# Down weights and the second shared half cast to bf16 in DRAM, in a fused attention and mixture-of-experts kernel

**Profiler page.** The page is one execution under the profiler, slowest core; times in us unless marked ns, Lnnn a source line. Parts: engine busy times, 40 slices in busy tenths (PEclk is TensorE's granted clock), DMA queues, the critical chain, the costliest instruction groups (busy, mean ns, idle before and its releaser), DMA issues.

```text
span 5051.7 us, 90576 instructions; the slowest of 8 cores (4936.9 to 5051.7 us)
## 1 busy us (share of the span) xinstructions
PE 4385.0 (87%) x35061; PEld 3299.1 (65%) x35258; DVE 1564.4 (31%) x4258; ACT 1070.6 (21%) x1939; POOL 757.0 (15%) x794
## 2 busy tenths in 40 slices
PE   1799999998799798989899899999985778778777
PEld 1577777766577575767677676767764556556555
DVE  3677777664000000000000000000002445445445
ACT  1344344431122121212122121212210011011011
POOL 0000000000222222222222222222210000000000
PEclk6899999999899899999999999999997889889888
DMA  9322333323717464191914555551156442442442
GB/s 168 93 87 81 89 101 101 101 85 75 148 45 140 98 126 101 56 168 54 180 51 100 132 110 130 114 128 50 39 110 146 158 156 105 158 159 103 156 159 101
DMA packets 174081, 563.18 MB, mean 111 GB/s; under 512 B 80992, under 2 KB 81248, under 8 KB 133984
## 3 DMA queue, kind: packets, MB, share of 16 engines
q0 software_dynamic: 113760, 290.78, 29.3%
q1 hardware_dynamic: 59904, 266.59, 13.9%
HBM read 1627.68 MB, written 199.23 MB: 362 GB/s over the span
## 4 chain that ended last, share of the span: by engine, by line
PE 68%; DMA 12%; DVE 11%; another core or an unknown queue 4%; issue 4%; DVEq 1%; ACT 1%; POOL 0%; SPq 0%; ACTq 0%; POOLq 0%
PE ps L288 46%; PE ps L311 19%; DMA fx<-x_d 5%; DMA xr<-xn_d,tix 3%; PE ps L336 2%; DVE st L652 2%; DMA out<-fy 1%; DVE fy L906 1%; DMA xb<-x 1%; DMA yr_d<-ys 1%; DVE fy L926 1%; DVE st L908 1%; DMA frb<-yr_d,rpo 1%; DVE xb L647 1%
## 5 line engine op out<-in xcount | busy, mean ns | idle before, releaser
L288 PE MATMUL ps<-xT,wgu 128*128 128x256 bf16 x24992 | 2816.9, 275 | 303.9 <-DVE act L576 259.5
L288 PEld LDWEIGHTS ps<-xT,wgu 128*128 128x128 bf16 x24992 | 2453.6, 99 | 634.0 <-issue 321.1
L311 PE MATMUL ps<-wdn,act 128*128 128x512 bf16 x6051 | 1382.7, 382 | 31.0 <-DVE fy L906 20.3
L576 DVE TENSOR_TENSOR act<-sil,ps 128x256 bf16<-128x256 f32 x605 | 254.4, 421 | 2612.0 <-ACT sil L431 2334.7
L311 PEld LDWEIGHTS ps<-wdn,act 128*128 128x128 bf16 x6248 | 603.2, 98 | 698.4 <-issue 45.3
L431 ACT ACTIVATE sil<-ps 128x256 f32<-128x256 f32 x605 | 232.0, 384 | 2193.9 <-PE ps L288 2129.7
L1042 POOL DMA_INDIRECT wgu<-wgu_in,wix x429 | 425.1, 991 | 1201.0 <-PE ps L288 905.7
L469 ACT ACTIVATE xT<-ps 128x1024 bf16<-128x1024 bf16 x220 | 225.0, 1024 | 523.3 <-PE ps L336 523.3
L460 ACT ACTIVATE ys<-ps 128x512 f32<-128x512 f32 x440 | 261.1, 594 | 319.9 <-PE ps L311 286.3
L1046 POOL DMA_INDIRECT wdn<-wdn_in,wix x156 | 154.6, 991 | 828.2 <-PE ps L311 777.9
L336 PE MATMUL ps<-cmat,xr 128*128 128x128 bf16 x1760 | 138.3, 224 | 157.7 <-DMA xr<-xn_d,tix 154.1
(11 more groups left out here) (132 smaller groups left out, 1638.3 us busy)
## 6 DMA issues: line engine op xcount, KB each, us to landing
yr_d<-ys SPq DMA_DIRECT2D x156, 512.0 KB
ysh_d<-ys SPq DMA_DIRECT2D x64, 512.0 KB
fy<-ysh_d SPq DMA_DIRECT2D x32, 1024.0 KB, 10.4
out<-fy SPq DMA_DIRECT2D x32, 1024.0 KB, 5.7
wgu<-sgu_in POOLq DMA_DIRECT2D x22, 1024.0 KB
xb<-x POOLq DMA_DIRECT2D x32, 512.0 KB, 10.8
x_d<-xb SPq DMA_DIRECT2D x32, 512.0 KB, 5.0
xn_d<-xr SPq DMA_DIRECT2D x32, 512.0 KB, 3.5
```

Of the source, the lines that this page charges most:

```text
L288: m = t.matmul(bank[:, part * 256:(part + 1) * 256], wgu[i][:, hc * 256 + part * 128: hc * 256 + part * 128 + 128], xT[:, hc * 256:(hc + 1 ...
L311: m = t.matmul(bank[:, :], act[:, fc * 256 + tt * 128: fc * 256 + tt * 128 + 128], wdn[h4][:, fc * 512:(fc + 1) * 512], start=(fc == 0), s ...
L576: v.tensor_tensor(act[:, i * 256:(i + 1) * 256], sil[n % 2][:, :], bank[:, 256:512], op=ALU.mult).then_inc(v_act, 1)
```

**Starting point.**

| what | value |
|---|---|
| time, median of 3 executions | 5033.98 us (5032.06 to 5625.13) |
| profiled execution: time | 5053.27 us |
| profiled execution: span of its slowest core | 5051.7 us |
| spans of the 8 cores | 4936.9 to 5051.7 us |
| TensorE matmul busy | 4385.0 us, 87% |
| VectorE busy | 1564.4 us, 31% |
| ScalarE busy | 1070.6 us, 21% |
| GpSimd's DMA queue (casting loads, rows) | 290.78 MB, 29.3% of the 16 DMA engines |
| SyncE's DMA queue | 266.59 MB, 13.9% |

**Computes.**

```python
x = L0_attn_x                                        # [16, 2048, 2048]
x = x + layernorm(dilated_attention(layernorm(x)))
x = x + layernorm(ffn(layernorm(x)))

def ffn(x):                                          # T tokens, H=2048, F=1408, E=8
    scores = softmax(x @ gate_weight.T)
    topk_w, topk_idx = top_k(scores, 2)
    combine = zeros((T, E)).at[arange(T)[:, None], topk_idx].add(topk_w)
    gu = einsum('th,efh->tef', x, gate_up_weights)
    act = silu(gu[..., :F]) * gu[..., F:]
    y = einsum('tef,te,ehf->th', act, combine, down_weights)
    sgu = x @ shared_gate_up.T                       # shared width Fs = 2F
    return y + (silu(sgu[:, :Fs]) * sgu[:, Fs:]) @ shared_down.T
```

**Modification.** Three DRAM tensors in bf16 are added. During attention (loops 1 to 13), 32 DMAs from DRAM to DRAM cast the down weights of all experts, two or three in each loop, issued behind the loads of x. During routed blocks 8 to 22 one DMA after each block's weight loads casts one slab of the second shared half, 15 in all. The routed blocks load their down slabs from the bf16 copy, and the second shared half all 15 of its slabs. The experts' gate-and-up slabs and the first shared half are loaded from float32 as before. All these DMAs are on GpSimd's queue.

```diff
+    wdn_d = nc.dram_tensor("wdn_d", [NE * 4 * 128, NF * 512], BF16, kind="Internal").ap()
+    sgu_d = nc.dram_tensor("sgu_d", [NF * 128, 4096], BF16, kind="Internal").ap()
+    sdn_d = nc.dram_tensor("sdn_d", [4 * 128, NF * 512], BF16, kind="Internal").ap()
...
+            def cast_down(n):
+
+                g.dma_start(wdn_d[n * 128:(n + 1) * 128, :],
+                            wdn_in[n * 128:(n + 1) * 128, :]).then_inc(d_wdb, 16)
+
+            def cast_shared(i):
+
+                if i < NF:
+                    g.dma_start(sgu_d[i * 128:(i + 1) * 128, :],
+                                sgu_in[(NF + i) * 128:(NF + i + 1) * 128, :]).then_inc(d_shb, 16)
+                else:
+                    o = (i - NF) * 128
+                    g.dma_start(sdn_d[o: o + 128, :],
+                                sdn_in[512 + o: 512 + o + 128, :]).then_inc(d_shb, 16)
+
+            def load_second(i):
+                if i < NF:
+                    g.dma_start(wgu[i][:, :], sgu_d[i * 128:(i + 1) * 128, :]).then_inc(d_w[i], 16)
+                else:
+                    o = (i - NF) * 128
+                    g.dma_start(wdn[i - NF][:, :], sdn_d[o: o + 128, :]).then_inc(d_w[i], 16)
...
-                    g.indirect_dma_start(wdn[i - NF][:, :], None, wdn_in[:, :], ix,
+                    g.indirect_dma_start(wdn[i - NF][:, :], None, wdn_d[:, :], ix,
...
             for k in range(NG - 2):
                 g.wait_ge(d_x1[k % 2], 32 * (k // 2 + 1))
                 g.wait_ge(v_xn2, 2 * k + 2)
                 load_x(k + 2)
+                if k >= 1:
+
+                    for n in range((k - 1) * 32 // 13, k * 32 // 13):
+                        cast_down(n)
...
                         fetch_rows(j)
+                    if i == NF and j == R0:
+                        g.wait_ge(d_wdb, 16 * 32)
                     slab_free(j - 1, i)
                     load_routed(j, i)
+                if 8 <= j - R0 < 23:
+                    cast_shared(j - R0 - 8)
+            g.wait_ge(d_shb, 16 * 15)
             for i in range(15):
                 slab_free(S0 - 1, i)
-                load_shared(1, i)
+                load_second(i)
```

More of the change, by code:

```diff
@@ L209, in build_program @@
         d_xts = sem("d_xts")
+        d_wdb, d_shb = sem("d_wdb"), sem("d_shb")
         d_ys = [sem(f"d_ys{i}") for i in range(3)]
@@ L1020, in load_x, with load_first @@
                                 ).then_inc(d_x[n % 2], 16)
-            def load_shared(part, i):
+            def load_first(i):
                 if i < NF:
                     g.dma_start(wgu[i][:, :],
-                                sgu_in[(part * NF + i) * 128: (part * NF + i + 1) * 128, :]
-                                ).then_inc(d_w[i], 16)
+                                sgu_in[i * 128:(i + 1) * 128, :]).then_inc(d_w[i], 16)
                 else:
-                    o = (part * 4 + i - NF) * 128
+                    o = (i - NF) * 128
                     g.dma_start(wdn[i - NF][:, :], sdn_in[o: o + 128, :]).then_inc(d_w[i], 16)
+            def cast_down(n):
[13 more added lines that the diff above has]
+                else:
+                    o = (i - NF) * 128
+                    g.dma_start(wdn[i - NF][:, :], sdn_d[o: o + 128, :]).then_inc(d_w[i], 16)
             def slab_free(B, i):
@@ L1072, in _ @@
             for i in range(15):
-                load_shared(0, i)
+                load_first(i)
             for k in range(NG - 2):
```

**Forecast.** TensorE sets the pace except where weights are replaced, where it waits for rows queued behind weight slabs. 5034 - 100 (expert loads) - 45 (second shared half) + 15 (down casts) = 4904; predicted 4905 us, 8 times in 10 between 4850 and 4990.

**Effect.** Run time went down by 1.7%.

The change made the kernel faster: 4952.37 us (median of 4) against 5036.36 us (median of 4), ratio 0.9834 with a 95% interval of 0.9812 to 0.9856. The predicted time was 4905 us, in a range of 4850 to 4990. The gain is 1.7%, so it is the outcome "within 2%", to which the prediction gave 0.32, and not "over 2%", to which it gave 0.62. In some executions one die (cores 0 to 3, or 4 to 7) ran at a lower granted clock than the other and the time was several per cent longer; the medians include such executions, while ratios, comparisons and traces here leave them, or the cores of such a die, out.

What follows compares the result with a forecast made beforehand.

Steps and rivals of the forecast that it cites:

- An expert load gives back 16 us, 120 us in eight, because bytes read are what costs: Eight expert loads, stalls averaging 19 us: down slabs fall from 32 to 16 us as bf16, giving back about 120 us.
- Shared casts ahead of the rows cost 20 us in all: Expert loads: a shared cast of 6 to 8 us stands ahead of the gathered rows, taking some 20 us off the gain.
- Loading the shared half as bf16 gives 45 us: Change to the second shared half: loading 17.3 MB as bf16 takes 48 us less, of which 45 are counted.
- The down casts cost 15 us in attention: 13 attention blocks: casts writing 46 MB, 256 us of DMA time, add 15 us through delayed rows and stores.
- The strongest way to the other side, casts three times slower than loads and no gain, 5090 us: Attention: slow casts hold back x's next rows in the queue, 15 us or more a block; 5090 us; slower given 0.06.

**Why the prediction was right in its direction, and the gain 47 us short of it.**

Forecast were 4905 us, 4850 to 4990; measured were 4952 us. Main cause: the down weights, halved in bytes, take most of the stall out of the eight expert loads, and the casts of the second shared half, which stand in GpSimd's queue while experts are loaded, cost more than the shared half's shorter load gives, so that some 40% of that gain is lost. With the down weights alone in bf16 the ratio was 0.9729, 4876 to 4900 us; with the second shared half alone in bf16 the kernel was some 30 us slower than before (5053 and 5065 us); together they are the measured 4952 us. Putting each shared cast behind the gathered token rows that the next block needs, instead of ahead of them, and nothing else, gave 4890 and 4910 us.

*An expert load gives back 16 us, 120 us in eight, because bytes read are what costs.* Right in size for cores in step. With the down casts moved ahead of everything, the two cores of a pair (0 and 1, 2 and 3, and so on) in step and no shared casts, the waits of the first five loads fell from 22 to 25 us to 5 to 8 us, all row waits of core 3 from 142.1 to 35.3 us, and the stage of the routed blocks by 116.0 us on core 3 and 124.5 us on core 2. With the same down casts made in attention but all weights still loaded from float32, the time stayed as it was (ratio 1.0007), so it is the loads' size and not the casts' presence. In the change the cores of a pair were out of step, which the prediction did not foresee, and this gave more: with the down weights alone the routed stage fell by 178.7 and 176.8 us on these cores.

*Shared casts ahead of the rows cost 20 us in all.* This is the step that failed most. I priced a cast at 6 to 8 us by its bytes at the loads' rate, which makes about three loads. From issue to landing a cast of core 3 took 11.5 us (gate-and-up) and 12.8 us (down) in the median, four loads were hit, whose casts stood behind the slabs and landed 53 to 64 us after their issue, and against the down weights alone the routed stage grew by 115.0 us on core 3 and 82.9 us on core 2. Of core 3's 115 us, 98 us are waits for rows, 104.2 against 6.4 us, and 14 us are TensorE's own work, at a granted clock of 0.98 over the stage against 1.00. The queue's order accounts for about half of the waits: with the casts behind the rows 53.2 us stay. A cast then stands ahead of the next weights, which is the likely reason, not shown by itself.

*Loading the shared half as bf16 gives 45 us.* Right in size: core 3's TensorE lost 50.3 us between 3760 and 3840 us before (14.11 and 15.57 us of work in its two halves), and 14.2 us between 3720 and 3800 us after. The last stage of core 3 went from 1281.1 to 1227.5 us; against the down weights alone it is 37.6 us shorter (core 2: 28.4 us). So 28 to 54 us, by what it is held against.

*The down casts cost 15 us in attention.* Mis-sized, and of another form: one core of each pair lost 33 us (cores 0, 3, 4 and 6 issued their first routed load at about 1260 us), the other none (1227 us). I priced them at the loads' 180 GB/s, 256 us in all. Put ahead of everything, on all cores at once, they write 111 GB/s at a DMA share of 1.01 and take some 415 us for 46 MB. With the float32 reads that is 333 GB/s a core in DRAM traffic (three times 111), beside 360 GB/s (twice 180) of the loads, which only read there. The Trainium skill, in HBM Reference under Specifications (TRN2), gives the two cores of a pair 716 GB/s together, about 358 each. Both numbers, measured with both cores of a pair at the same work, lie within 7% of that share.

That it is the pair is seen in the trace of the change, with each core's time counted from its own start. Casts issued one behind another land 12.5 us apart (median of 73) where the pair's other core casts all the while, and 7.2 us apart (median of 40) where it does not. So a cast beside which the other core does not cast takes, in the median, no more than the 8 us of the forecast (1.44 MB at 180 GB/s), and two at once take 1.7 times as long. Three casts of core 3 (KB each, median us from issue to landing), issued at 318 us with core 2 casting too, and at 1031 us as core 2's ended:

```profile
wdn_d<-wdn_in POOLq DMA_DIRECT2D x3, 1408.0 KB, 38.5
...
wdn_d<-wdn_in POOLq DMA_DIRECT2D x3, 1408.0 KB, 24.0
```

How the delay of one core comes about is seen in one block. Before, on core 3, the store of x1 (x with the attention's part added), the next rows of x and the statistics that need them (start us, busy us, what):

```profile
985.43 1.21 SPq L1120 DMA_DIRECT2D x_d<-xb  x2
...
993.52 1.05 POOL L1018 DMA_DIRECT2D xb<-x  x2 [66.66 <-DVE xr L660]
...
1005.66 0.69 DVE L596 BATCH_NORM_STATS2 st<-xb 128x6 f32<-128x512 bf16 x1 [2.40 <-DMA xb<-x]
```

and the same block after:

```profile
1012.07 1.21 SPq L1155 DMA_DIRECT2D x_d<-xb  x2
...
1029.85 1.08 POOL L1023 DMA_DIRECT2D xb<-x  x2 [72.98 <-DMA x_d<-xb]
...
1039.52 0.69 DVE L601 BATCH_NORM_STATS2 st<-xb 128x6 f32<-128x512 bf16 x1 [9.60 <-DMA xb<-x]
```

The load of x waits for the store to land, now 17.8 us after its issue instead of at most 8.1. Core 3's own casts were over by then, its DMA share (last but one) in the 35 us before being 0.19:

```profile
970.00:1005.00 35.00, 34.81 (x304) 26.63 (x303) 23.21 (x85) 11.37 (x22) 0.00 (x0) 0.98 0.19 48
```

From 1005 to 1030 us SyncE's queue alone kept core 3's DMA engines busy, while on core 2, in the same stretch of its own time, GpSimd's queue did, with casts (packets, MB, share of 16 engines; core 3 first):

```profile
q1 hardware_dynamic: 1055, 4.40, 94.1%
...
q0 software_dynamic: 224, 3.98, 95.8%
```

SyncE's 4.40 MB thus took 94.1% of 25 us, where before the change 5.24 MB, from 970 to 1005 us, took 41.0% of 35 us. So what holds the rows of x up there is not the core's own casts ahead of them in its queue, as the prediction's way to a slower kernel had it, but slower stores.

All eight cores show the same. Of the stores of x1 between 240 and 1090 us, 55 lay for over half of their time beside casts of the pair's other core and took 8.0 us to land (median; at most 18.2); 125 lay beside no casts and took 4.4 us (at most 7.2); none lay beside casts of its own core. Before the change the median was 4.8 us. A core that is a little behind has its stores under the other's casts and so falls further behind: core 3 issued its casts 10 us after core 2's at 793 us, and 34 us after them at 996 us. This is read from the traces; in no run did one core of a pair cast alone. Loading 8.4 MB a block more on the even cores, without writes to DRAM, delayed neither core of a pair, so whether it takes writes stays open.

*The strongest way to the other side, casts three times slower than loads and no gain, 5090 us.* With both cores of a pair casting, the casts were 1.6 times slower than the loads (111 against 180 GB/s), and casts whose copies nothing read left the time as it was. With the down weights alone, their casts included, the kernel was 2.7% faster, so a gain was left.

In sum, on core 3, which became the slowest, the routed stage gave 64 us where 100 were forecast, the last stage 54 where 45 were, and attention took 34 where 15 were: 83 us in all, 5035.4 to 4952.4. The terms that were mis-sized are the price of the shared casts (20 forecast, 115.0 and 82.9 measured) and that of the down casts. That the time still fell inside the range is in part luck: with the down weights alone, the cores out of step, an expert's smaller load gave 57 to 59 us more in all than the 120 forecast, which hides much of what the shared casts cost beyond their price.

**What to carry to other kernels.**

Background transfers in a queue that also carries what the next block needs are not free because the DMA share is low on average: price them at the moments when the queue is full, and keep them out of those (here some 50 to 70 us were lost to casts that wrote 17 MB). Price a cast from DRAM to DRAM by what it reads and writes together, and for both cores of a pair where both cast at once: here 12.5 us against 7.2 us a cast. Time each half of a change that has two by itself: here one half alone was better than both.

**What the runs showed of the hardware that was not expected.**

The two cores of a pair disturb each other most when they do the same at the same time. Before the change the waits of cores 2 and 3 were 22 to 25 us at the first five loads, which both did within 4 us of each other, and 6 to 12 us at the last three, which they did about 57 us or more apart (2838.56 and 2781.10 us for the sixth). Cores 0 and 1 did the same: 27.2 and 25.9 us at their first load, 4 us apart, and 8.3 and 11.4 us at their second, 65 us apart. With the down weights alone one core came out of attention 32 us late, and the pair then waited for rows 6.4 and 10.7 us in the whole span; with the same weights and the cores in step the routed stage was 52 to 63 us longer (2405.7 and 2412.4 us against 2353.4 and 2349.7 us). Which core of a pair falls behind differs from run to run: cores 0, 3, 4 and 6 with the change, 0, 3, 4 and 7 with the down weights alone.
